# Another order around the mixer's end: block norms earlier on VectorE, query parts ahead of the last scaling, query products in halves

## The chip, the cores and the metric

The kernel runs on one core of one Trainium2 chip. TensorE (PE in the profile) multiplies, its weight loads are listed apart as PEld. VectorE (DVE), ScalarE (ACT) and GpSimd (POOL) work element by element, SyncE (SP) starts the DMAs. The engines run side by side and meet at semaphores. The metric is the device time of one execution in microseconds; lower is better.

## The reference, cut to what matters

One decoder layer for 8 sequences of 256 tokens of width 128 (2048 tokens), with a context of 1601 rows per sequence:

```python
x = x + mixer(layernorm(x))                    # state-space mixer, scan over 256 steps
x = x + attention(layernorm(x), ctx, ctx)      # 16 heads of 8, one shared key/value head, 1601 keys
x = x + experts(layernorm(x))                  # 8 experts, two per token, and a shared one
```

The change lies where the first line ends and the second begins:

```python
# end of the mixer, for each token
y = y * silu(z)
y = y * rsqrt(mean(y * y) + 1e-5) * norm_weight
x = x + y @ W_out
# start of the attention
xn = (x - mean(x)) / sqrt(var(x) + 1e-5)
q  = xn @ Wq + bq
s  = q @ k.T                                    # per head, then softmax over 1601 keys
```

## The kernel before, in words

Everything is written out by hand: each engine has its own instruction list, executed strictly in the order in which it is written, and waits on semaphores by count. There is no scheduler. A program block ends for all engines together: no engine starts the next block before every engine, SyncE's list of DMA issues included, has ended the one before.

The tokens lie as 16 tiles of 128 (two tiles per sequence). Four tiles, 512 tokens, form a token block r = 0 to 3. The program has two large blocks.

The first one holds the projections, the keys of all sequences, and then the mixer, one `body(b)` for each sequence b = 0 to 7 on each engine. In a body TensorE does `products(b)` (L1231), `turn_y(b-1)` (L1270, transposes of the gated result), `state(b)` (L1242, L1246), `project_y(b-1)` (L1278, times W_out), `turn_b(b+1)` and `turn_c(b+1)` (L1174, L1185), `outputs(b)` (L1253 to L1260) and `sum_seg(b+1)` (L1209 to L1218). VectorE does `rotate_b(b+1)` (L451 to L454, needed by `turn_b`), `mix(b)` (L969, needed by `outputs(b)`), `keep_raw(b-1)` (L991, L992: it saves the projected result and the sums of squares) and `gate_y(b)` (L978, L981, L983; L981 reads the outputs, L983 ends the gating). ScalarE does `save_yt(b-1)` (L746, needed by `project_y`), `save_state(b)` (L729 to L731, needed by `outputs(b)`), `save_btt`, `save_ctt` (L709, L714), `make_decays(b+1)` (L720, behind `sum_seg(b+1)`) and `square_y(b)` (L738, L739). GpSimd prepares the rotated C and the scaled inputs of the following sequence.

Beside it the token blocks that are done are carried on, as far as there is room:

- `mean_square(r)` on VectorE and `roots(b)` on ScalarE in bodies 3, 5 and 7 give the root mean square of block 0, 1, 2.
- `scale_block(r)` adds the scaled result to x: block 0 on VectorE in body 4 (L1018), blocks 1 and 2 on GpSimd behind its last mixer step (L598, L601).
- `variances(r)` (L1006 to L1012) gives the moments for the next norm, and `normalise_block(r)` (L1024) the norm itself: block 0 in bodies 4 and 5. Of block 1 the variances stand at the end of body 7, the norm in the second program block on GpSimd (L1899).
- The queries of block 0: `turn_normed(0)` (L1302), `make_queries(0)` (L1308), then they are split into three bfloat16 parts: `first_part` (L781, L783) and `second_part` (L787) on ScalarE, `split_queries` (L605) and `last_part` (L609) on GpSimd between and after them. SyncE writes each part to DRAM (L512, 4 DMAs for each of 3 parts) and reads them back in the layout that the scores want (L526, 6 DMAs). The first score products need them.

The second program block starts with the maxima of the first pass: 64 units (`units_first`), each a product of 512 columns on TensorE (L1949; the rests L1953) and a maximum over it on VectorE (`take_unit`, L1643), in a ring of three PSUM banks (`SLOTS`). Between the units TensorE turns the normed tokens of blocks 1, 2, 3 (`turn_normed`, L1931) and makes their queries (`make_queries`, L1937). ScalarE fills constant rows (`set_rests`, L1521 to L1524), takes the roots (L1503) and makes the query parts. Behind the units come 16 passes of scores, exponentials and weighing, in which further units run beside the scores, and then the experts.

## Time and profile before

| | us |
|---|---|
| median of 3 runs | 817.48 (816.06 to 817.59) |
| profiled execution | 816.25 |
| its span, first to last instruction | 814.4 |
| TensorE busy | 768.0 (94%) |
| VectorE busy | 681.0 (84%) |
| ScalarE busy | 571.2 (70%) |
| GpSimd busy | 137.3 (17%) |
| mean granted TensorE clock | 0.95 of 2.4 GHz |

The profile's second part cuts the span in 40 slices of 20.4 us and gives busy tenths of each engine and the granted clock:

```profile
PE   3998988679999999999999999999999999999997
DVE  6488887388999999999999999999999999655563
PEclk9998998655799999999999999999999999999999
```

From slice 12 on (about 244 us) TensorE is full; that is the long run of the passes. The change touches slices 5 to 10, roughly 117 to 215 us: bodies 4 to 7 of the mixer (body 4 starts at 111.65 us, body 7 at 144.26), the end of the first program block (the second starts at 163.5), and the 64 first units up to the first pass, which starts at 209.5. In slices 7 to 10 the clock column is at 5 to 7 and TensorE is not full.

### The profile page before, as it was taken

How to read it: one execution, taken by the hardware profiler on the slowest of the kernel's cores; microseconds unless marked ns; L12 is line 12 of the kernel's file. 1: busy time of each engine (PE TensorE's matmuls, PEld its weight loads, DVE VectorE, ACT ScalarE, POOL GpSimd, SP SyncE). 2: the span in 40 equal slices, each digit the busy share in tenths (PEclk: the TensorE clock that was granted, in tenths of full speed). 3: DMA queues.
4: the chain of work that ended last, by engine and by line, in shares of the span. 5: the costliest groups of instructions: out<-in, count | busy, mean ns of one | idle time of the engine just before them, and what ended most of it. 6: DMA issues, size and time to landing. Idle time of an engine off the chain costs nothing.

```text
span 814.4 us, 16088 instructions
## 1 busy us (share of the span) xinstructions
PE 768.0 (94%) x5972; PEld 318.1 (39%) x5972; DVE 681.0 (84%) x1382; ACT 571.2 (70%) x1145; POOL 137.3 (17%) x284
## 2 busy tenths in 40 slices
PE   3998988679999999999999999999999999999997
PEld 1665876512233333333333333333333333433545
DVE  6488887388999999999999999999999999655563
ACT  2767565442588888888888888888888888775230
POOL 4057884263200000000000000000000000000000
PEclk9998998655799999999999999999999999999999
DMA  6170000110100000000000000000000000000000
GB/s 194 71 217 2 2 2 1 26 44 19 40 10 8 19 1 17 18 1 17 2 18 17 1 20 15 2 19 2 16 20 1 16 3 1 2 2 0 14 14 27
DMA packets 20061, 18.72 MB, mean 23 GB/s; under 512 B 6920, under 2 KB 16272, under 8 KB 19984
## 3 DMA queue, kind: packets, MB, share of 16 engines
q1 hardware_dynamic: 19984, 17.70, 7.8%
q8 instruction: 48, 0.79, 0.4%
q14 instruction: 29, 0.24, 0.1%
HBM read 14.46 MB, written 2.62 MB: 21 GB/s over the span
## 4 chain that ended last, share of the span: by engine, by line
PE 76%; DVE 2%; POOL 1%; issue 0%; ACT 0%; DVEq 0%; POOLq 0%
PE PS L1997 25%; PE PS L1988 15%; PE PS L1977 14%; PE PS L1949 10%; PE PS L2087 2%; PE PS L2065 2%; PE PS L2067 2%; PE PS L2008 1%; DVE XS L1643 1%; PE PS L1937 1%; PE PS L1953 1%; PE PS L2077 1%; PE PS L2026 0%; PE PS L2044 0%; PE PS L1931 0%; POOL SCR L1899 0%
## 5 line engine op out<-in xcount | busy, mean ns | idle before, releaser
L1643 DVE TENSOR_REDUCE XS<-PS 128x1 f32<-128x512 f32 (+1 forms) x832 | 498.9, 662 | 26.0 <-PE PS L1949 23.9
L1573 ACT ACTIVATE Z<-PS 128x512 f32<-128x512 f32 x832 | 429.6, 602 | 81.3 <-PE PS L1988 79.0
L1949 PE MATMUL PS<-KSall,SCR 64*128 64x512 bf16 x768 | 262.3, 401 | 5.9 <-DMA SCR<-q_parts 3.2
L1977 PE MATMUL PS<-SCR,KSall 64*128 64x512 bf16 x832 | 233.5, 381 | 0.0
L1988 PE MATMUL PS<-SCR,XS 64*128 64x512 bf16 x832 | 230.8, 378 | 0.0
L1997 PE MATMUL PS<-Z,Vall 128*32 128x512 f32 x1664 | 221.6, 605 | 0.6 <-ACT Z L1573 0.6
L1977 PEld LDWEIGHTS PS<-SCR,KSall 64*128 64x128 bf16 x832 | 58.2, 94 | 169.6 <-ACT Z L1573 142.6
L1949 PEld LDWEIGHTS PS<-KSall,SCR 64*128 64x128 bf16 x768 | 57.9, 94 | 92.2 <-DVE XS L1643 66.3
L1988 PEld LDWEIGHTS PS<-SCR,XS 64*128 64x128 bf16 x832 | 60.0, 95 | 45.2 <-issue 0.5
L1884 POOL TENSOR_TENSOR ONall<-XS 128x32 f32<-128x32 f32 x64 | 13.3, 241 | 331.9 <-PE PS L1988 284.4
L1997 PEld LDWEIGHTS PS<-Z,Vall 128*32 128x32 f32 x1664 | 32.7, 108 | 49.0 <-ACT Z L1573 38.8
L1582 ACT ACTIVATE Z<-PS 128x512 f32<-128x512 f32 x20 | 11.9, 596 | 36.7 <-PE PS L2065 36.6
L1869 POOL CAST XS<-XS 128x16 bf16<-128x16 f32 x16 | 3.2, 198 | 178.9 <-DVE XS L1649 178.9
L2065 PE MATMUL PS<-SCR,WG 128*128 128x512 f32 x40 | 21.9, 629 | 0.0
L366 ACT ACT_TABLE_LOAD x16 | 20.5, 1283 | 1.8 <-PEq L336 1.6
L2067 PE MATMUL PS<-SCR,WU 128*128 128x512 f32 x40 | 20.4, 592 | 0.0
L720 ACT ACTIVATE SCR<-PS 128x512 f32<-128x512 f32 x16 | 8.7, 598 | 14.8 <-PE PS L1218 14.8
L1096 PE MATMUL PS<-Win,SCR 128*128 128x512 f32 x32 | 18.4, 660 | 0.5 <-ACT SCR L640 0.5
L1278 PE MATMUL PS<-Wout,SCR 128*128 128x128 f32 x64 | 10.9, 322 | 6.4 <-ACT SCR L746 6.4
L981 DVE TENSOR_TENSOR SCR<-SCR,PS 128x512 f32<-128x512 f32 x8 | 5.5, 687 | 13.6 <-PE PS L1260 13.6
L1765 DVE TENSOR_TENSOR X<-X,PS 128x512 f32<-128x512 f32 x4 | 2.8, 688 | 16.2 <-PE PS L2087 16.2
L1089 PE MATMUL PS<-CST,SCR 128*128 128x128 f32 x16 | 3.6, 311 | 13.1 <-DVE SCR L164 13.1
(267 smaller groups left out, 795.2 us busy)
## 6 DMA issues: line engine op xcount, KB each, us to landing
SCR<-in_ctx SPq DMA_DIRECT2D x8, 768.0 KB
SCR<-q_parts SPq DMA_DIRECT2D x64, 48.0 KB
q_parts<-SCR SPq DMA_DIRECT2D x36, 32.0 KB
X<-in_x SPq DMA_DIRECT2D x2, 512.0 KB, 5.0
SCR<-q_parts SPq DMA_DIRECT2D x32, 32.0 KB
out<-X SPq DMA_DIRECT2D x4, 256.0 KB, 2.3
SCR<-q_parts SPq DMA_DIRECT2D x32, 16.0 KB
SCR<-XS SPq DMA_DIRECT2D x32, 6.0 KB
```

The source lines that it names most:

```text
L366: nc.scalar.activation(warmth[:, k:k + 1], eps[:, :], function)
L1096: nc.tensor.matmul(bank(ZX[c]), xnT[b % 2][:, c, :], Win[:, 0:2 * DI], start=True, stop=True)
L1573: nc.scalar.activation(PB[(p * KT + kt) % PBUFS][:, j, :], bank(fill_bank(n)), ACT.Exp).then_inc(fill_taken, 1)
L1643: nc.vector.tensor_reduce(out, of, axis=AX.X, op=ALU.max, negate=True).then_inc(unit_taken, 1)
L1884: last = nc.gpsimd.tensor_tensor(to[:, :, :, hh, :], made, by, ALU.mult)
L1949: last = nc.tensor.matmul(bank(slot), Q[:, qt * P:(qt + 1) * P], K[:, s * 512:(s + 1) * 512], start=True, stop=True)
L1977: nc.tensor.matmul(bank(fill_bank(n)), KSall[rows, p // 2, kt * P:(kt + 1) * P], QS[p % QBUFS][rows, j // 2 * 512:(j // 2 + 1) * 512], sta ...
L1988: nc.tensor.matmul(bank(fill_bank(n)), KSR[p // 2 % 2][rows, kt * P:(kt + 1) * P], QR[p % QBUFS][rows, j // 2 * 512:(j // 2 + 1) * 512], s ...
L1997: last = nc.tensor.matmul(PS[32 * j:32 * j + 32, ACC, :], Vall[:, p // 2, kt, :], PB[(p * KT + kt) % PBUFS][:, j, :], start=kt == 0, stop= ...
L2065: nc.tensor.matmul(bank(GATE[i % 2]), WG[:, k * P:(k + 1) * P], X3T[:, tokens(q)], start=True, stop=True).then_inc(gate_made, 1)
L2067: nc.tensor.matmul(bank(UP[i % 2]), WU[:, k * P:(k + 1) * P], X3T[:, tokens(q)], start=True, stop=True).then_inc(up_made, 1)
L2087: last = nc.tensor.matmul(bank(DOWN)[:, t * D:(t + 1) * D], Hb[q % 2][:, k, t * P:(t + 1) * P], WD[:, k, :], start=k == 0, stop=k == HT - 1)
```

## The change

Five edits, all of order but the last.

- VectorE, body 4: `scale_block(0)` and `variances(0)` stand ahead of `gate_y(4)` instead of behind it.
- VectorE, body 7: it begins with `variances(1)`, which stood at its end, and ends with `normalise_block(1)`, which GpSimd did in the second program block. ScalarE's `roots(7)` takes the root for it.
- Queries of block 0: on TensorE `make_queries(0)` stands ahead of `sum_seg(7)` instead of behind it. On ScalarE `square_y(6)` goes behind `second_part(0)`, and `second_part(0)` goes behind `save_yt(6)` and `save_state(7)`. On GpSimd `last_part(0)` goes ahead of `scale_block(2)`.
- Second program block: `turn_normed(1)` follows unit 2 instead of unit 8; ScalarE does `save_normed(1)` ahead of `set_rests()`.
- `make_queries(1)`, `(2)` and `(3)` are two products of 256 columns behind two neighbouring units (12 and 13, 26 and 27, 40 and 41) instead of one of 512 columns behind unit 14, 26, 40.

```diff
@@ ScalarE, first program block
-                    square_y(b)
+                    if b < B - 2:
+                        square_y(b)
@@ roots(b)
-                    if r == 1:
-                        act.wait_ge(var_ready, 1)
-                        nc.scalar.activation(st[:, 2, 0:4], st[:, 1, 0:4], ACT.Sqrt).then_inc(var_made, 1)
+                    if r:
+                        act.wait_ge(var_ready, r)
+                        nc.scalar.activation(st[:, 2, 4 * r - 4:4 * r], st[:, 1, 4 * r - 4:4 * r], ACT.Sqrt).then_inc(var_made, 1)
@@
-                    if b == B - 2:
-                        first_part(0)
-                second_part(0)
+                first_part(0)
                 save_yt(B - 2)
                 save_state(B - 1)
+                second_part(0)
+                square_y(B - 2)
                 roots(B - 1)
@@ VectorE, first program block
-                    if not last:
+                    if last:
+                        variances(1)
+                    else:
                         rotate_b(b + 1, 1 - h)
@@
-                    gate_y(b)
                     if b == 4:
                         scale_block(0)
+                        variances(0)
+                    gate_y(b)
                     if b == 5:
                         normalise_block(0)
-                    if b in VARIANCES:
-                        variances(VARIANCES[b])
+                    if last:
+                        normalise_block(1)
@@ GpSimd, end of the first program block
                 split_queries(0)
+                last_part(0)
                 scale_block(2)
-                last_part(0)
@@ GpSimd, second program block
-                normalise_block(1)
                 normalise_block(2)
@@ TensorE, first program block
                     outputs(b, h)
+                    if b == B - 2:
+                        make_queries(0)
                     if not last:
                         sum_seg(b + 1)
@@
-                make_queries(0)
                 body(B - 1, 1, last=True)
@@ ScalarE, second program block
-                root_variance(1)
                 act.wait_ge(rms_ready, len(blocks))
                 nc.scalar.activation(rs[:, 2, NT - 4:], rs[:, 1, NT - 4:], ACT.Sqrt).then_inc(rms_made, 1)
+                save_normed(1)
                 set_rests()
                 root_variance(2)
-                save_normed(1)
@@ TensorE, second program block
-                def make_queries(r):
+                def make_queries(r, half):
...
+                    n = slice(half * TB // 2, (half + 1) * TB // 2)
+                    made = nc.tensor.matmul(bank(QB[r % 2])[:, n], WqS[:, :], xqT[:, tokens(r)][:, n], start=True, stop=True)
+                    if half:
+                        made.then_inc(q_made, 1)
@@
-                    if n == 8:
+                    if n == 2:
                         turn_normed(1)
-                    if n == 14:
-                        make_queries(1)
+                    if n in (12, 13):
+                        make_queries(1, n - 12)
```

The same instructions as rows of each engine's list. First VectorE in body 4, before; L1018 is `scale_block(0)`, L1006 to L1012 are `variances(0)`, L978 to L983 `gate_y(4)`, L451 the start of `rotate_b(6)`:

```order
L999 TENSOR_SCALAR rs<-rs 128x4
L1000 RECIPROCAL rs<-rs 128x4
L978 TENSOR_TENSOR SCR<-XS,hb 128x512
L981 TENSOR_TENSOR SCR<-SCR,PS 128x512
L983 TENSOR_TENSOR SCR<-SCR,Z 128x512
L1018 SCALAR_TENSOR_TENSOR X<-SCR,rs,X 128x128 x4
L1006 BN_STATS BS<-X 128x6 x4
L1009 BN_AGGR MV<-BS 128x2 x4
L1011 TENSOR_SCALAR st<-MV 128x4
L1012 RECIPROCAL st<-st 128x4
L451 TENSOR_TENSOR SCR<-TRIG,BCD 128x256
```

And now:

```order
L999 TENSOR_SCALAR rs<-rs 128x4
L1000 RECIPROCAL rs<-rs 128x4
L1018 SCALAR_TENSOR_TENSOR X<-SCR,rs,X 128x128 x4
L1006 BN_STATS BS<-X 128x6 x4
L1009 BN_AGGR MV<-BS 128x2 x4
L1011 TENSOR_SCALAR st<-MV 128x4
L1012 RECIPROCAL st<-st 128x4
L978 TENSOR_TENSOR SCR<-XS,hb 128x512
L981 TENSOR_TENSOR SCR<-SCR,PS 128x512
L983 TENSOR_TENSOR SCR<-SCR,Z 128x512
L450 TENSOR_TENSOR SCR<-TRIG,BCD 128x256
```

The gating has moved behind the scaling and the moments; the rotation for the next sequence still stands behind all of them.

Next ScalarE from the decays of body 6 to the end of the first program block, before; L738 and L739 are `square_y`, L781 and L783 `first_part(0)`, L787 `second_part(0)`, L746 `save_yt(6)`, L729 to L731 `save_state(7)`:

```order
L720 ACTIVATE SCR<-PS 128x512 x2
L738 ACTIVATE SCR<-SCR 128x256
L739 ACTIVATE SCR<-SCR 128x256
L781 ACTIVATE ONall<-PS,bqS 128x512
L783 CAST ONall<-ONall 128x512
L787 CAST ONall<-ONall 128x512
L746 COPY SCR<-PS 128x512
L729 COPY SCR<-PS 64x2x64
L730 COPY SCR<-PS 64x2x64
L731 COPY SCR<-PS 128x256
L366 ACT_TABLE_LOAD
```

And now (its lines in the first block are numbered one lower):

```order
L719 ACTIVATE SCR<-PS 128x512 x2
L781 ACTIVATE ONall<-PS,bqS 128x512
L783 CAST ONall<-ONall 128x512
L745 COPY SCR<-PS 128x512
L728 COPY SCR<-PS 64x2x64
L729 COPY SCR<-PS 64x2x64
L730 COPY SCR<-PS 128x256
L787 CAST ONall<-ONall 128x512
L737 ACTIVATE SCR<-SCR 128x256
L738 ACTIVATE SCR<-SCR 128x256
L366 ACT_TABLE_LOAD
```

`save_yt(6)` and `save_state(7)` now stand ahead of the second part, and the squares of sequence 6 behind it.

Last TensorE at the start of the second program block, before and then now; L1949 (now L1954) are units, L1931 (L1933) `turn_normed`, L1937 (L1940) `make_queries`:

```order
L1949 MATMUL PS<-KSall,SCR 128x512 x9
L1931 MATMUL PS<-CST,SCR 128x128 x4
L1949 MATMUL PS<-KSall,SCR 128x512 x6
L1937 MATMUL PS<-SCR,WqS 128x512
```

```order
L1954 MATMUL PS<-KSall,SCR 128x512 x3
L1933 MATMUL PS<-CST,SCR 128x128 x4
L1954 MATMUL PS<-KSall,SCR 128x512 x10
L1940 MATMUL PS<-SCR,WqS 128x256
L1954 MATMUL PS<-KSall,SCR 128x512
L1940 MATMUL PS<-SCR,WqS 128x256
```

The turn moves from behind the ninth unit to behind the third, and one unit now stands between the halves of a query product.

## Rows read from the trace of the kernel before

**Rows 1.** Chain that ended last, second block's start; start us, us, what

```profile
167.97 3.15 POOL SCR L1899 x4
```

**Rows 2.** Timeline of TensorE, bodies 5 to 7; start us, us, instruction, idle before it

```profile
123.53 1.13 PE L1278 MATMUL PS<-Wout,SCR 128*128 128x128 f32 x8 [0.39 <-ACT SCR L746]
127.91 0.63 PE L1174 MATMUL PS<-CST,SCR 128*128 128x128 f32 x4 [3.25 <-DVE SCR L454]
...
143.21 1.13 PE L1308 MATMUL PS<-ONall,WqS 128*128 128x512 f32 x2
...
149.25 2.04 PE L1278 MATMUL PS<-Wout,SCR 128*128 128x128 f32 x8 [2.49 <-ACT SCR L746]
151.08 1.81 PE L1253 MATMUL PS<-SCR 128*128 128x64 f32 x8
```

**Rows 3.** Stretches: length, busy PE, PEld, DVE, ACT, POOL, clock, DMA share, GB/s

```profile
149.20:213.70 64.50, 54.07 (x154) 20.09 (x156) 48.53 (x109) 22.22 (x42) 30.13 (x34) 0.50 0.12 31
127.90:135.06 7.16, 7.15 (x41) 6.05 (x42) 3.54 (x7) 4.33 (x8) 1.48 (x3) 0.54 0.00 0
107.62:111.65 4.03, 4.03 (x42) 3.49 (x42) 2.81 (x6) 3.34 (x6) 3.27 (x6) 1.00 0.02 4
```

**Rows 4.** Timeline of SyncE's queue, block 0's query parts and reading back

```profile
146.82 12.65 SPq L512 DMA_DIRECT2D q_parts<-ONall  x12
160.78 2.35 SPq L526 DMA_DIRECT2D SCR<-q_parts  x6
```

**Rows 5.** One line's issues on SyncE: duration ns min/median/max, first and last start

```profile
L512 SPq DMA_DIRECT2D q_parts<-ONall x12: 565/566/725, 146.8 to 158.9; - x12
```

**Rows 6.** Timeline of VectorE, bodies 4 to 7 and the block's end

```profile
119.43 0.69 DVE L981 TENSOR_TENSOR SCR<-SCR,PS 128x512 f32<-128x512 f32 x1 [1.09 <-PE PS L1260]
120.15 1.47 DVE L983 TENSOR_TENSOR SCR<-SCR,Z 128x512 f32<-128x512 f32 x1
...
125.21 0.98 DVE L451 TENSOR_TENSOR SCR<-TRIG,BCD 128x256 f32<-128x256 f32 x1
...
145.57 1.28 DVE L969 TENSOR_TENSOR SCR<-SCR,PS 128x512 f32<-128x512 f32 x2 [1.75 <-PE PS L1231]
...
156.28 0.92 DVE L983 TENSOR_TENSOR SCR<-SCR,Z 128x512 f32<-128x512 f32 x1
...
161.55 0.42 DVE L992 COPY SCR<-PS 128x256 f32<-128x256 f32 x1
```

**Rows 7.** Timeline of the start of the second block, units and norms

```profile
164.52 1.03 PE L1949 MATMUL PS<-KSall,SCR 64*128 64x512 bf16 x3 [3.23 <-DMA SCR<-q_parts]
...
180.50 1.12 PE L1931 MATMUL PS<-CST,SCR 128*128 128x128 f32 x4
...
172.85 1.89 DVE L1643 TENSOR_REDUCE XS<-PS 128x1 f32<-128x512 f32 x3 [1.96 <-PE PS L1949]
...
182.20 3.68 DVE L1643 TENSOR_REDUCE XS<-PS 128x1 f32<-128x512 f32 x6 [0.49 <-PE PS L1949]
187.33 6.07 DVE L1643 TENSOR_REDUCE XS<-PS 128x1 f32<-128x512 f32 x10 [1.45 <-PE PS L1949]
...
170.06 0.20 ACT L1503 ACTIVATE st<-st 128x4 f32<-128x4 f32 x1
```

**Rows 8.** Timeline of ScalarE, tail of body 6 and body 7

```profile
146.12 0.62 ACT L783 CAST ONall<-ONall 128x512 bf16<-128x512 f32 x1
148.00 0.62 ACT L787 CAST ONall<-ONall 128x512 bf16<-128x512 f32 x1 [1.26 <-POOL ONall L605]
148.53 0.58 ACT L746 COPY SCR<-PS 128x512 f32<-128x512 f32 x1
```

**Rows 9.** Timeline of GpSimd behind its last mixer step

```profile
138.18 1.28 POOL L601 TENSOR_TENSOR X<-X,SCR 128x512 f32<-128x512 f32 x1
...
151.62 2.57 POOL L598 TENSOR_SCALAR SCR<-SCR,rs 128x128 f32<-128x128 f32 x4 [3.65 <-ACT rs L773]
...
155.50 1.15 POOL L609 TENSOR_TENSOR ONall<-ONall 128x512 bf16<-128x512 f32 x1
```

More of the change, by code:

```diff
@@ L425, in build @@
             ROOTS = {3: 0, 5: 1, 7: 2}
-            VARIANCES = {4: 0, 7: 1}
             def rows_of(r):
@@ L1932, in turn_normed @@
                     last.then_inc(normed_turned, 1)
-                def make_queries(r):
+                def make_queries(r, half):
                     pe.wait_ge(normed_saved, r + 1)
                     after(pe, q_biased, r - 1)
-                    nc.tensor.matmul(bank(QB[r % 2]), WqS[:, :], xqT[:, tokens(r)], start=True, stop=True).then_inc(q_made, 1)
+                    n = slice(half * TB // 2, (half + 1) * TB // 2)
+                    made = nc.tensor.matmul(bank(QB[r % 2])[:, n], WqS[:, :], xqT[:, tokens(r)][:, n], start=True, stop=True)
+                    if half:
+                        made.then_inc(q_made, 1)
                 def fill_unit(n):
@@ L2126, in _ @@
                     fill_unit(n)
-                    if n == 8:
+                    if n == 2:
                         turn_normed(1)
-                    if n == 14:
-                        make_queries(1)
+                    if n in (12, 13):
+                        make_queries(1, n - 12)
                     if n == 20:
                         turn_normed(2)
-                    if n == 26:
-                        make_queries(2)
+                    if n in (26, 27):
+                        make_queries(2, n - 26)
                     if n == 36:
                         turn_normed(EARLY)
-                    if n == 40:
-                        make_queries(EARLY)
+                    if n in (40, 41):
+                        make_queries(EARLY, n - 40)
                     if n == TURN_UNIT:
```

## The prediction

> **What bounds the kernel now.** I read the slices of the page first, then the chain of waits from 140 us on, then each engine's timeline from body 4 to the first pass, and last the table of stretches for the clock. The slices show that the passes, from slice 12 on, are TensorE-bound and that the change does not enter them. So the question is only how much earlier the first pass starts.
>
> Ahead of it three stretches are bound by waits. In bodies 4 to 6 TensorE has one long wait: 3.25 us for VectorE's L454, the rotation that stands behind scaling and moments of block 0 [rows 2]. Behind it the granted clock fell: the same instructions take 7.16 us at 127.90 (clock 0.54, nearly all of it the 1.2 GHz level) and 4.03 us at 107.62 (1.00, 2.4 GHz) [rows 3]. In body 7 TensorE waits 2.49 us for L746, which stands on ScalarE behind the second query part, which itself waited 1.26 us for GpSimd [rows 2, 8]; then the clock fell again and stayed at the lower level from 149.2 to 213.7 us [rows 3]. The program block ends with SyncE: its last six issues end at 160.78 + 2.35 = 163.13, VectorE's last copy already at 161.97 [rows 4, 6]. In the second block TensorE waits for the data to 164.52, and from there VectorE bounds: 64 units of about 0.61 us each (3.68 us for 6) with holes in them. The holes are 1.96 us behind the turn of block 1 (it waits for GpSimd's norm, in the chain with 3.15 us), 0.49 us behind each of the two other turns and 1.45 us behind each of two query products; the third query product falls beside VectorE's own moments and makes none [rows 1, 7].
>
> **The change, part by part.** Times are in the trace of before.
>
> *A, body 4.* VectorE waited 1.09 us for the outputs ahead of L981 [rows 6]. Scaling and moments, about 3.7 us, now lie in front and fill that wait. They move behind nothing new, so the rotation starts up to 1.09 us sooner, at 124.1 instead of 125.21 [rows 6]. What pays for it is the gating, which ends with the start of the rotation: 124.1 instead of 120.15 + 1.47 = 121.62, 2.5 us later. Behind the gating hang, before, 123.53 - 121.62 = 1.91 us of squares and transposed copy until `project_y(4)` [rows 2, 6]; that puts it at 126.0, with 1.1 us of work, and `turn_b(6)` at 127.1 instead of 127.91: 0.8 us gained. If L983 no longer takes 1.47 us but the 0.92 of the other row, it is 1.4. I take 1.1. TensorE's idle time is not removed here, it is moved: a short hole ahead of `turn_y(4)`, 0.39 and 3.25 us become one of about 2.5 to 3 in front of `turn_y(4)`, a short one, and nearly none ahead of `turn_b(6)`. The clock can fall again or not. Falling costs 7.16 - 4.03 = 3.1 us, as before, so the change in it lies between 0 and -3.1; I take 0, because the new hole is nearest in length to the old one and to the 2.49 us that also ended in a fall.
>
> The 1.47 us of L983 stands beside GpSimd's work on the inputs. In the Trainium skill, SBUF — State Buffer, on the shared port pair, a VectorE operation with two SBUF inputs and a GpSimd operation that reads SBUF exclude each other for a whole instruction. By that rule the moved scaling (two SBUF inputs, four instructions) now meets GpSimd's rotations instead of L983, and the 0.5 us is handed from one to the other; the sum would keep 0.8 for A instead of 1.1.
>
> *B, body 7 to the block's end.* `make_queries(0)` and `sum_seg(7)` swap places; both are needed before `products(7)`, so products, turn and state keep their times and state ends at 149.25 - 2.49 = 146.76 [rows 2]. The swap brings nothing to the first part either: on ScalarE it stands behind `make_decays(7)`, which waits for the sums and is now 1.1 us later (the 1.13 of L1308). `square_y(6)`, about 1.1 us, has left that place, so `first_part(0)` ends again at 146.74 [rows 8]. The gain comes behind it. `save_yt(6)` follows at once, 0.58 us, to 147.3, and `project_y(6)` starts at 147.45 instead of 149.25: 1.8 us. TensorE's hole shrinks from 2.49 to about 0.7, so I expect the clock to hold through projection and outputs. Those took 151.08 - 149.25 = 1.8 and from 151.08 to about 155.4 (L983 at 156.28 less L981's 0.7, with hand-over) = 4.4 us at the lower level; by the ratio 4.03 / 7.16 = 0.56 they take 1.0 and 2.5, and the outputs end at 151.0 instead of 155.4.
>
> What is late next is VectorE's `keep_raw(6)`, which waits for the squares. ScalarE: state copies to 148.2 (about 0.9), `second_part(0)` to 148.9 (GpSimd's L605 is done 1.26 us behind the first part, at 148.0), squares to 150.0. So VectorE copies and does L978 to 151.3, then L981 and L983 (0.7, and 0.7 to 0.9) to 152.8, against 157.20 before [rows 6]. ScalarE's `roots(7)`, behind the squares with a table load, ends about 151.8, in time for `normalise_block(1)`, 1.6 us, which lies beside `turn_y(7)`, squares, copy and `project_y(7)`. That tail took 161.97 - 157.20 = 4.8 us, so VectorE ends at 157.6 even with the lower clock back. `variances(1)`, 1.7 us, at the start of body 7 fills the 1.75 us for which L969 waited on the products [rows 6]; its own wait, for GpSimd's L601, is over at 139.46, some 4 us ahead of it [rows 9].
>
> GpSimd: `last_part(0)` no longer stands behind `scale_block(2)`, which started at 151.62 and put it to 155.50 + 1.15 = 156.65 [rows 9]. It can run at 149.0 to 150.2. Now SyncE's own issuing is the limit: 12 DMAs of 0.566 us from 146.9 end at 153.7; then the landing as before, 160.78 less the end of the last issue at 146.82 + 12.65 = 159.47, 1.3, and six issues, 2.35: 157.4 instead of 163.13, 5.7 us sooner [rows 4, 5]. VectorE's 157.6 stands beside it. I take B = -5.6. Bounds: if the clock falls again in front of the outputs, they end at 147.45 + 1.8 + 4.4 = 153.7, the gating at 155.3 and VectorE at 160.0: B = -3.1. `scale_block(2)` behind `roots(7)` ends at 151.9 + 3.9 = 155.8, covered.
>
> *C, the units.* The data relation to the block's start stays. The turn of block 1 no longer waits for GpSimd. It now stands behind unit 2, while VectorE is still in the moments of block 2; at worst it makes the 0.49 us hole of its like: 1.96 - 0.49 = 1.5 gained. ScalarE now holds `set_rests`, some 6 us, behind `save_normed(1)`, so it starts about 3 us later; root and norm of block 2 are queued behind it. Before, the root was at 170.06, 6.6 us into the block, and the turn of block 2 at 180.50, 17 us into it [rows 7]. 10 us plus GpSimd's 3.15 is 13.3, still 2.7 us ahead of the turn (at 16). SyncE's loads behind it have more room yet.
>
> The halves: a whole product delays VectorE by 1.45 us because the ring of three units, 1.83 us, hides only that much of product (2.0), unit (0.43) and hand-over. With one unit between, TensorE has 2.0 + 2 x 0.43 against four units, 2.44; TensorE gains only the difference of 0.61 and 0.43, 0.2 us a product, since the second half comes before the ring is full again. Two products count, the one beside the moments does not: 0.4. Bounds: 0 each, if the extra instruction and its weight load eat it, and 1.4 each, if the hole went away. I take C = -1.9.
>
> The start of the first pass runs at the lower clock for a while, 4.2 us before (209.5 to 213.7 [rows 3]); depending on where the clock rises that changes by up to 1.5 us either way, central 0.
>
> Sum: -1.1 - 5.6 - 1.9 = -8.6. Against the profiled execution's 816.25 (span 814.4 and 1.85 around it) that is 807.6; against the median of 817.48 it is 808.9. The profiled one is the lower of two levels, and how often the clock falls may differ between runs. I say 808.2.
>
> **Rivals.**
>
> - *No fall of the clock in body 5.* TensorE's new holes are each shorter than 3.25 us. Against it: the 2.49 us hole also ended in a fall. 3.1 us more: 805.1.
> - *The clock falls in body 7 all the same*, ahead of the outputs. For it: ScalarE's queue still makes TensorE wait there. B is -3.1: 810.7.
> - *Full clock into the units.* If TensorE stays at 2.4 GHz, turns and products halve, the holes (0.49 twice, 1.2 twice) go and the first pass starts fast: 3.3 and about 2 us more, 802.9. Against it: the stretch from 149.2 on was busy for 54.07 of 64.50 us at the lower level and did not rise [rows 3]. In the Trainium skill, TensorE: Matmul & The Clock Gate, "What's actually happening", the throttled state is the default and activity releases it; by that rule the denser units might bring the level back in this stage, but the rows of before speak against it.
> - *Nothing, the gain is hidden.* The first scores could wait for something not sooner, the parts of block 1 in DRAM or the constant rows. Against it: SyncE's list has over 10 us of room there. 816 to 818.
> - *Slower: the clock stays down.* The hole moved ahead of `turn_y(4)` makes the clock fall there, and with the waits for ScalarE's copy in each body it does not rise again before the block ends. Body 6 to state(7), 135.06 to 146.76, 11.7 us, then takes 0.77 times more, 9.0 us, and B is -3.1: 9.0 - 1.1 - 3.1 - 1.9 = +2.9 us, 819.7 from the same base (808.2 + 8.6 = 816.8). It decides if TensorE has a wait in each stretch between 127 and 135; before it had none there, and the clock came back.
>
> **How the numbers follow.** Forecast 0.50; no fall in body 5 0.20; fall in body 7 0.15; full clock in the units 0.05; hidden 0.05; clock stays down 0.05. The likeliest, 808.2, is the time. Its own range, with A from -0.8 to -1.4, B from -4.6 to -5.7, C from -1.1 to -3.9, the two bases 1.3 apart and 1.5 for the pass's start, is 805.5 to 811. The range to 8 in 10 takes in the second and third case: 803.5 to 812.5. A measurement of this kernel tells 0.2%, 1.6 us, from no change. Faster by more: the first four cases, 0.90; within it: 0.05; slower: 0.05.
>
> **What would show it.** A: no wait for L454 worth the name ahead of `turn_b(6)`, a new one of 2 to 3 us ahead of `turn_y(4)`, and a clock dip that begins earlier or is missing. B: `last_part(0)` right behind `second_part(0)`; SyncE's 12 issues without a pause, some 6.8 us; `project_y(6)` waiting under 1 us; the second block starting about 6.5 us sooner. C: no hole of 1.96 us in the units, and still about 1.2 us in sum behind each of the last two query products. Wrong it is if a wait of SyncE for the third part remains, if VectorE waits at `variances(1)`, or if turn 2 waits for its norm.

## The result: 1.2% less, 806.4 us against 816.8

Four runs of the changed kernel gave a median of 806.42 us (805.49 to 808.45), four of the kernel before 816.77 us (815.98 to 817.59). The ratio is 0.9877, with a 95% interval from 0.9854 to 0.9899. Measured once more, the changed kernel had 806.27 us (805.65 to 806.61), 0.9868 [0.9853, 0.9884]. The forecast was 808.2 with a range from 803.5 to 812.5, so the time fell inside it and the sign was the one forecast. The terms of the sum fared worse than the sum, as the next sections show.

The profile after, first by the chain that ended last (start us, us, what), where it runs into the second program block:

```profile
143.79 0.63 ACT ONall L783
...
144.49 0.72 SPq L511
...
151.79 1.87 DMA q_parts<-ONall
...
155.68 1.76 DMA SCR<-q_parts
...
157.49 0.60 PE PS L1954
```

From the end of `first_part(0)` to the first unit this is SyncE's work and its landings, with no other engine in it: twelve issues, a landing, six issues, a landing. In the timelines of SyncE's queue, VectorE and GpSimd (start us, us, line, instruction, idle before and what ended it) the same stretch reads, against [rows 4, 6, 9]:

```profile
144.49 7.87 SPq L511 DMA_DIRECT2D q_parts<-ONall  x12
153.68 2.35 SPq L525 DMA_DIRECT2D SCR<-q_parts  x6
```

```profile
141.58 0.86 DVE L1006 BATCH_NORM_STATS2 BS<-X 128x6 f32<-128x128 f32 x4
...
143.19 1.27 DVE L969 TENSOR_TENSOR SCR<-SCR,PS 128x512 f32<-128x512 f32 x2
...
153.26 0.42 DVE L992 COPY SCR<-PS 128x256 f32<-128x256 f32 x1
```

```profile
146.37 1.16 POOL L608 TENSOR_TENSOR ONall<-ONall 128x512 bf16<-128x512 f32 x1 [0.73 <-ACT ONall L787]
```

SyncE's six last issues end at 153.68 + 2.35 = 156.03, where before they ended at 163.13 [rows 4]. VectorE is done at 153.68 and GpSimd's third part (L608) at 147.5, before SyncE asks for it. `variances(1)` (L1006 at 141.58) stands in front of L969 and neither waits.

TensorE's timeline, against [rows 2]:

```profile
123.97 0.63 PE L1273 MATMUL PS<-CST,SCR 128*128 128x128 f32 x4 [2.55 <-DVE SCR L983]
125.73 2.05 PE L1281 MATMUL PS<-Wout,SCR 128*128 128x128 f32 x8 [0.38 <-ACT SCR L745]
127.57 1.06 PE L1177 MATMUL PS<-CST,SCR 128*128 128x128 f32 x4
134.78 0.66 PE L1307 MATMUL PS<-CST,SCR 128*128 128x128 f32 x4 [0.77 <-DVE SCR L1024]
145.04 1.13 PE L1281 MATMUL PS<-Wout,SCR 128*128 128x128 f32 x8 [0.72 <-ACT SCR L745]
157.49 1.03 PE L1954 MATMUL PS<-KSall,SCR 64*128 64x512 bf16 x3 [4.49 <-DMA SCR<-q_parts]
```

The 3.25 us ahead of `turn_b(6)` (now L1177) are gone, and a hole of 2.55 stands ahead of `turn_y(4)`. `project_y(6)` waits 0.72 instead of 2.49 us. One wait is new: `turn_normed(0)` (L1307), 0.77 us, for VectorE's L1024. And three stretches of the table with the granted clock (length, busy PE, PEld, DVE, ACT, POOL, clock, DMA share, GB/s), against [rows 3]:

```profile
127.57:132.28 4.71, 4.71 (x41) 4.17 (x42) 2.03 (x4) 3.50 (x7) 2.92 (x5) 0.85 0.00 0
145.04:149.95 4.91, 3.31 (x28) 3.17 (x28) 2.50 (x6) 3.83 (x12) 2.66 (x4) 1.00 0.19 47
152.90:203.90 51.00, 44.24 (x115) 12.73 (x116) 43.20 (x92) 16.81 (x28) 22.04 (x25) 0.50 0.13 32
```

From `turn_b(6)` to `products(6)` it now takes 4.71 us at 0.85, where it took 7.16 at 0.54. The projection and outputs of sequence 6 run at 1.00, before at the lower level. The units run at 0.50 throughout, as before.

The 9.9 us between the spans (814.4 and 804.5) divide at four places that both timelines show. Starts of each, us:

| | before | after | gained in the stretch |
|---|---|---|---|
| `products(6)` | 135.06 | 132.28 | 2.78 |
| first unit | 164.52 | 157.49 | 4.25 |
| first pass | 209.52 | 201.05 | 1.44 |
| last products | 804.80 | 796.33 | 0.00 |
| length of the last products | 6.12 | 4.70 | 1.42 |

From the first pass to the last products it is 595.28 us in both. The last row is a stretch that no edit touches: 40 products behind everything that was edited, one row in each timeline:

```profile
804.80 6.12 PE L2087 MATMUL PS<-WD,XS 128*128 128x128 f32 x40 [0.83 <-DVE XS L1760]
```

```profile
796.33 4.70 PE L2092 MATMUL PS<-WD,XS 128*128 128x128 f32 x40 [0.83 <-DVE XS L1763]
```

Their granted clock is 0.76 and 1.00. The experiments found a third value, 7.43 to 7.52 us, in three kernels whose edits lie some 600 us and more ahead of them.

### The profile page after: what moved, and what is told of

It is laid out like the page before. It is cut to its first block, busy times and chain, and to the rows that moved or that the text cites. A ratio compares the mean times of both kernels' runs of the same rounds, so it can differ in the third digit from the quotient of the medians.

```text
span 804.5 us, 16100 instructions
## 1 busy us (share of the span) xinstructions
PE 760.8 (95%) x5978; PEld 313.0 (39%) x5978; DVE 681.0 (85%) x1386; ACT 570.8 (71%) x1145; POOL 133.2 (17%) x280
## 4 chain that ended last, share of the span: by engine, by line
PE 86%; DVE 5%; POOL 3%; issue 2%; ACT 1%; SPq 1%; DMA 1%; POOLq 0%; DVEq 0%; ACTq 0%
PE PS L2002 26%; PE PS L1993 16%; PE PS L1982 14%; PE PS L1954 10%; PE PS L2070 2%; PE PS L2092 2%; PE PS L2072 2%; PE PS L1099 2%; PE PS L1109 1%; PE PS L2013 1%; DVE XS L1646 1%; PE PS L1940 1%; SPq L511 1%; PE PS L1122 1%; PE PS L1958 1%
## 5 line engine op out<-in xcount | busy, mean ns | idle before, releaser
L1954 PE MATMUL PS<-KSall,SCR 64*128 64x512 bf16 x768 | 262.1, 400 | 6.5 <-DMA SCR<-q_parts 4.5
L1954 PEld LDWEIGHTS PS<-KSall,SCR 64*128 64x128 bf16 x768 | 58.0, 94 | 90.6 <-DVE XS L1646 63.6
L1887 POOL TENSOR_TENSOR ONall<-XS 128x32 f32<-128x32 f32 x64 | 13.3, 239 | 332.0 <-PE PS L1993 284.6
L719 ACT ACTIVATE SCR<-PS 128x512 f32<-128x512 f32 x16 | 8.7, 597 | 13.3 <-PE PS L1221 13.3
L1758 DVE TENSOR_TENSOR Z<-Z,PS 128x512 f32<-128x512 f32 x10 | 6.9, 687 | 8.9 <-ACT Z L1585 5.1
```

The costliest lines, as they stand in the source:

```text
L1887: last = nc.gpsimd.tensor_tensor(to[:, :, :, hh, :], made, by, ALU.mult)
L1954: last = nc.tensor.matmul(bank(slot), Q[:, qt * P:(qt + 1) * P], K[:, s * 512:(s + 1) * 512], start=True, stop=True)
```

## The experiments

Each kernel was profiled once, and one profile catches one course of the clock. So I read each by its stretches, and its median for the sum. All starts come from TensorE's timelines; the column "last products" is the length of the 40 products at the end.

| kernel | `products(4)` to `products(6)` | to first unit | to first pass | last products | median us |
|---|---|---|---|---|---|
| before | 23.41 | 29.46 | 45.00 | 6.12 | 816.77 |
| before, again | 23.67 | 29.77 | 44.97 | 6.32 | 817.56 |
| A alone | 19.86 | 29.96 | 45.00 | 7.43 | 814.36 |
| all but A | 23.43 | 24.81 | 43.59 | 6.23 | 810.96 |
| after | 20.44 | 25.21 | 43.56 | 4.70 | 806.42 |
| after, again | 19.95 | 25.33 | 43.57 | 4.70 | 806.27 |
| third part late | 19.26 | 29.70 | 43.56 | 6.26 | 811.94 |
| ScalarE's old order | 20.63 | 28.55 | 44.57 | 6.33 | 811.57 |
| whole products | 19.95 | 25.31 | 42.92 | 7.52 | 805.53 |
| halves four apart | 19.25 | 25.16 | 42.79 | 4.70 | 807.87 |
| no swap | 20.39 | 24.35 | 43.57 | 7.47 | 807.69 |
| three DMAs | 19.97 | 22.77 | 44.56 | 6.27 | 805.05 |
| three DMAs, no swap | 18.10 | 22.14 | 44.57 | 6.23 | 803.98 |
| all three edits | 18.11 | 22.16 | 43.75 | 6.33 | 803.36 |

**A alone: the kernel before with body 4's new order.**

```diff
+                    if b == 4:
+                        scale_block(0)
+                        variances(0)
                     gate_y(b)
-                    if b == 4:
-                        scale_block(0)
-VARIANCES = {4: 0, 7: 1}
+VARIANCES = {7: 1}
```

> Kernel before with edit A alone: scale_block(0) and variances(0) ahead of gate_y(4). Theory (A is small, the clock dip it moves comes back by itself): the rotation for sequence 6 ends about 0.5 us sooner and the kernel is 0.5 to 1.5 us faster on the median, with a clock dip in body 5 that starts some 3 us earlier than before and may be one step shorter. In the profile the new hole of TensorE ahead of turn_y(4) is about 2.5 us. Rival (the changed kernel's 2.8 us at the start of body 6 is A's own and does not hang on chance): 2.5 to 3 us faster.

Measured: 814.36 us (812.05 to 814.83, 6 runs), 0.9963 [0.9951, 0.9975], 3.0 us less than the 817.38 beside it. The rival won. TensorE's timeline and the stretch behind:

```profile
124.97 2.05 PE L1279 MATMUL PS<-Wout,SCR 128*128 128x128 f32 x8 [0.38 <-ACT SCR L746]
```

```profile
126.81:131.51 4.70, 4.70 (x41) 4.16 (x42) 2.04 (x4) 3.49 (x7) 2.92 (x5) 0.85 0.00 0
```

The clock still falls (2.05 us for the eight products that take 1.13 at full clock), but it is back within the next stretch, 4.70 us at 0.85 instead of 7.16 at 0.54. That alone is 2.5 us; `turn_b(6)` at 126.81 instead of 127.91 is the other 1.1. Of these 3.55 us the stretch to the first unit gives 0.5 back (29.96 instead of 29.46), and at the first pass 3.05 are left (206.47 instead of 209.52), as much as the medians show.

**All but A.** The same edit taken out of the changed kernel.

```diff
-                    if b == 4:
-                        scale_block(0)
-                        variances(0)
                     gate_y(b)
+                    if b == 4:
+                        scale_block(0)
+                        variances(0)
```

> Changed kernel with edit A taken back (gate_y(4) first again). Theory: 0.5 to 1.5 us slower than the changed kernel, so 807 to 808, about 1.1% under before; TensorE waits 3.2 us for L454 again, and the second program block starts about 1 to 2.5 us later than in the changed kernel. Rival: 2.5 to 3 us slower, 809.

Measured: 810.96 us (808.41 to 811.59), 0.9921 [0.9908, 0.9934]; that is 810.96 - 806.35 = 4.6 us more than the mean of the two medians of after, above both expectations. Not all of it is A. The first pass starts at 203.80, 2.75 and 3.28 us later than in the two profiles of after, and the last products took 6.23 us where both had 4.70. The wait is back and the whole stretch runs at half clock:

```profile
127.69 1.09 PE L1177 MATMUL PS<-CST,SCR 128*128 128x128 f32 x4 [3.10 <-DVE SCR L453]
```

```profile
127.69:135.40 7.71, 7.71 (x40) 6.60 (x42) 3.53 (x7) 4.33 (x8) 1.47 (x3) 0.50 0.00 0
```

**The kernel before, once more**, unchanged, to see whether the length of that dip is the kernel's or luck.

> The kernel before, run and profiled once more, nothing changed. In its first profile the half clock of body 5 lasted 6.8 us (128.7 to 135.5) and there was one of 3.4 us in the last products (6.1 us long instead of 4.70). Theory that the length of the first belongs to the kernel (two VectorE holes on TensorE in body 4 ahead of it): 6.8 us again, or 6.8 to 10.2, and turn_normed of body 6 waits some 3.2 us again; the time 816 to 818. Rival that this length falls by chance and the 3.0 us of the VectorE order alone were luck: 3.4 us or none at all here. Of the last products both theories say: any of 4.7, 6.2 or 7.5 us.

Measured: 817.56 us (816.2 to 818.85, 10 runs), 1.0003 [0.9991, 1.0015]. The stretch from `turn_b(6)` to `products(6)`:

```profile
127.83:135.54 7.71, 7.49 (x40) 6.60 (x42) 3.53 (x7) 4.33 (x8) 1.46 (x3) 0.50 0.00 0
```

Here the dip was longer than in the first profile. Its ends, cut by short windows (busy PE and more, then clock, DMA share, GB/s), in this profile and then in that of after:

```profile
126.00:128.00 2.00, 0.17 (x1) 0.20 (x2) 1.86 (x5) 0.00 (x0) 1.64 (x3) 0.71 0.00 0
136.00:138.00 2.00, 2.00 (x22) 1.88 (x19) 1.97 (x6) 1.80 (x6) 2.00 (x5) 0.73 0.00 0
```

```profile
125.50:126.00 0.50, 0.27 (x1) 0.54 0.00 0
128.50:129.00 0.50, 0.50 (x4) 0.55 0.00 0
```

Between these rows the clock is 0.50. A clock of 0.71 over 2 us is 1.16 us at the lower level, and so on. So the lower level lasts 10.2 us here and 3.4 us in after. By such rows it was 6.8 us in the first profile of before, 10.2 in all but A, 3.4 in nine of the eleven profiles with A, and two have no dip in body 5 at all (the last two rows of the table). The table's second column says the same: without A 23.41, 23.67 and 23.43 us in three profiles, with A 18.10 to 20.63 in eleven. The shorter dip belongs to the order on VectorE. Among the nine that have one, what differs is where it lies and the hole ahead of `turn_y(4)`, 1.76 to 2.64 us. Why two of the eleven have none the runs don't show: two profiles with a dip have the same hole as they (1.76 and 1.77 us).

**The third part late**: `last_part(0)` behind `scale_block(2)` again.

```diff
-                last_part(0)
                 scale_block(2)
+                last_part(0)
```

> Changed kernel with last_part(0) behind scale_block(2) again on GpSimd. Theory (this order carries most of B): the third part is made at 154 instead of 147.5 us, SyncE's last four issues end at 156.5, landing 1.3, six issues 2.4: the block ends at about 160.2 instead of 156.0, the kernel is 4 us slower than the changed one (810.5). Rival (VectorE's chain and the clock carry B): under 1 us slower.

Measured: 811.94 us (810.73 to 812.8), 0.9937 [0.9924, 0.995]. SyncE's queue:

```profile
143.42 12.37 SPq L511 DMA_DIRECT2D q_parts<-ONall  x12
```

To the first unit it takes 29.70 us instead of 25.21, 4.5 more: the theory holds. SyncE's twelve issues take 12.37 us again, because the last ones wait for the third part. In the profiled pair the rest is 1.6 us of the last products, less 1.2 from `products(4)` to `products(6)`, where the dip was as long (3.4 us) but the hole ahead of `turn_y(4)` 1.76 instead of 2.55 us; the medians are 5.5 apart.

**ScalarE's old order** in the tail of body 6.

```diff
+                square_y(B - 2)
                 first_part(0)
+                second_part(0)
                 save_yt(B - 2)
                 save_state(B - 1)
-                second_part(0)
-                square_y(B - 2)
```

> Changed kernel with ScalarE's old order at the tail: square_y(6) first, then both query parts, then save_yt(6) and save_state(7). Theory: project_y(6) starts at about 148 instead of 145.0, TensorE's hole is 3.6 us and the clock falls before the outputs; SyncE's chain is 1.1 us later, VectorE's chain ends at 158 to 160 instead of 153.7 and takes over: 2 to 4 us slower than the changed kernel. Rival (only SyncE's chain counts): 1.1 us slower.

Measured: 811.57 us (811.52 to 813.16), 0.9933 [0.9919, 0.9947]. TensorE at `project_y(6)`, and VectorE's last copies:

```profile
148.19 2.05 PE L1281 MATMUL PS<-Wout,SCR 128*128 128x128 f32 x8 [3.69 <-ACT SCR L745]
```

```profile
160.20 0.17 DVE L991 COPY rs<-SCR 128x2 f32<-128x2 f32 x1 [3.25 <-PE PS L1281]
```

TensorE waits 3.69 us, the projection then takes 2.05 instead of 1.13 us, and VectorE's last copies start only at 160.20, behind everything that SyncE does there (its loads end at 157.29). This is the course that the prediction feared for B, the clock falling ahead of the outputs, but 3.3 us later than in its bound: here VectorE ends 28.2 us behind `products(6)`, there it was 160.0 - 135.06 = 24.9, because `project_y(6)` now waits behind the squares and both query parts. So both releases were needed, GpSimd's for SyncE's chain and ScalarE's for VectorE's, and each alone leaves 3.3 to 4.5 us on the table.

**The changed kernel again**, as the measure for the next three.

> The changed kernel once more, as the base for the three beside it: 0.987 to 0.989 of the kernel before. Its runs should differ by where the clock falls and rises: if the theory holds that the last 1.4 us of the profiled difference came from a clock dip in the last products (4.70 against 6.12 us) and not from the change, the median stands 8.5 to 9 us under before and not 10.

Measured: 806.27 us (805.65 to 806.61), 0.9868 [0.9853, 0.9884]; its stretches repeat those of after within 0.5 us. The expectation for the median missed: it stands 11.1 us under the 817.36 beside it and not 8.5 to 9. The last products took 4.70 us again, and no profile of a kernel without A shows that value. So the short end came back with the changed kernel, though no edit asks for it; whether it hangs on the change the runs don't show.

**Whole query products** instead of halves, behind units 12, 26 and 40.

```diff
-                    if n in (12, 13):
-                        make_queries(1, n - 12)
+                    if n == 12:
+                        make_queries(1)
```

> Changed kernel with whole query products (512 columns) behind units 12, 26 and 40 instead of halves. Theory (the halves gain nothing: 2 x 1.15 us of TensorE against 2.0, and VectorE's holes are 0.59 + 0.99 against 1.45): 0.1 to 0.3 us faster than the changed kernel, holes of 1.45 us twice. The prediction's step: 0.4 us slower.

Measured: 805.53 us (803.83 to 808.74), 0.9867 [0.9845, 0.9889]: no difference in the median. In the stretch there is one, 42.92 instead of 43.56 us, more than the 0.1 to 0.3 expected. VectorE's timeline of the units, changed kernel first, then whole products:

```profile
177.53 0.69 DVE L1646 TENSOR_REDUCE XS<-PS 128x1 f32<-128x512 f32 x1 [0.59 <-PE PS L1954]
179.21 5.47 DVE L1646 TENSOR_REDUCE XS<-PS 128x1 f32<-128x512 f32 x9 [0.99 <-PE PS L1954]
```

```profile
177.65 6.07 DVE L1646 TENSOR_REDUCE XS<-PS 128x1 f32<-128x512 f32 x10 [1.45 <-PE PS L1951]
```

Halves with one unit between make holes of 0.59 + 0.99 = 1.58, a whole product one of 1.45. TensorE's rows say why. Changed kernel:

```profile
175.73 1.22 PE L1940 MATMUL PS<-SCR,WqS 128*128 128x256 f32 x2
176.88 0.60 PE L1954 MATMUL PS<-KSall,SCR 64*128 64x512 bf16 x1
```

Kernel before:

```profile
184.68 2.07 PE L1937 MATMUL PS<-SCR,WqS 128*128 128x512 f32 x2
```

From the start of a half to that of the unit behind it is 1.15 us, so two take 2.3 against the 2.0 of the whole. The holes are 0.13 us more a product. By the starts of VectorE's rows the second and the third product lose 0.24 and 0.23 us in all, since the rows grow too (a unit alone takes 0.69), and the first, beside the moments, another 0.17: together the 0.64.

**Halves four places apart**, so that the ring of scores fills between them.

```diff
-                    if n in (26, 27):
-                        make_queries(2, n - 26)
+                    if n in (26, 30):
+                        make_queries(2, (n - 26) // 4)
```

> Changed kernel with the second halves of products 2 and 3 four units behind the first (26 and 30, 40 and 44) instead of one. Theory (the ring of three units is full again after some three units, so a half alone makes a hole of 0.5 to 0.6 us or less): holes of 0.59 + 0.5 instead of 0.59 + 0.99, 0.4 us faster for each product, 0.8 in sum. Rival (each half costs its 0.8 us wherever it stands): no change.

Measured: 807.87 us (804.18 to 808.69), 0.9882 [0.9864, 0.9901]. In the profile the holes are as the theory has them, 0.59 for each of the four halves of the last two products (one row of four stands here), and the stretch takes 42.79 us, 0.8 less than after:

```profile
176.25 2.48 DVE L1646 TENSOR_REDUCE XS<-PS 128x1 f32<-128x512 f32 x4 [0.59 <-PE PS L1954]
```

The median shows nothing of it: five runs lie between 804.18 and 808.69, and a step of 1.4 us in the last products is larger than what was to be found. As a gain of the kernel's time it is not shown.

**No swap**: `make_queries(0)` behind `sum_seg(7)` again.

```diff
-                    if b == B - 2:
-                        make_queries(0)
                     if not last:
                         sum_seg(b + 1)
+                    if b == B - 2:
+                        make_queries(0)
```

> Changed kernel with make_queries(0) behind sum_seg(7) again. Theory (the swap delays the decays and with them first_part(0), which stand ahead of it on ScalarE): the first part ends at 143.5 instead of 144.4 us, SyncE's chain and the block end 0.8 us sooner, 0.8 us faster than the changed kernel. Rival (queries sooner help): 1 us slower.

Measured: 807.69 us (805.11 to 808.57), 0.9879 [0.986, 0.9898]. SyncE starts at 143.59 instead of 144.49, and the first unit comes 24.35 us behind `products(6)` instead of 25.21. SyncE's queue:

```profile
143.59 7.87 SPq L511 DMA_DIRECT2D q_parts<-ONall  x12
```

The swap itself costs 0.9 us where SyncE bounds. The profiled run gave it back in the last products, 7.47 us, 2.8 longer than in after (clock 0.61), and the median can't tell.

**Three DMAs**: in the block's end SyncE issues only the three parts that its six loads read; the other nine stand at the second block's start, ahead of the loads that need them.

```diff
-                    for b in range(TB // L):
-                        for g in range(2):
-                            sp.dma_start(q_dram[b, g, i]...
+                    sp.dma_start(q_dram[0, 0, i]...
-                sp.wait_ge(q_in_dram[0], 16 * 2 * PARTS * TB // L)
+                sp.wait_ge(q_in_dram[0], 16 * PARTS)
```

> After the change SyncE issues twelve query-part DMAs (7.9 us) and, behind their landing, six loads (2.35 us) in the block's end; the second block starts at 156.44, 2.8 us behind VectorE's last copy (153.68). Here SyncE issues only the three parts DMAs that the six loads read, and the other nine stand at the start of the second block. Theory that SyncE's chain alone sets the block's end: it shrinks by 9 x 0.66 = 5.9 us, the loads end near 150.5, and VectorE's copy (153.7) or GpSimd's end (152.9) decides instead: second block near 154.1, 2.3 us sooner, first unit 155.2 if its loads have landed, the first pass near 198.8, time near 804. Rival that the nine DMAs at the second block's start push its own loads back: the first unit waits for them longer than the 4.49 us it waits now, and the first pass starts no sooner (201) or up to 4 us later; time 806.4 to 810.

Measured: 805.05 us (803.68 to 807.73), 0.9857 [0.9838, 0.9875]. SyncE's queue, then VectorE, then TensorE:

```profile
143.85 3.65 SPq L509 DMA_DIRECT2D q_parts<-ONall  x3
148.81 2.36 SPq L522 DMA_DIRECT2D SCR<-q_parts  x6
```

```profile
153.67 0.42 DVE L989 COPY SCR<-PS 128x256 f32<-128x256 f32 x1
```

```profile
154.41 1.01 PE L1956 MATMUL PS<-KSall,SCR 64*128 64x512 bf16 x3 [1.00 <-PEq L388]
...
157.02 5.99 PE L1956 MATMUL PS<-KSall,SCR 64*128 64x512 bf16 x10 [0.56 <-DVE XS L1648]
```

The loads end at 151.17, and the block ends behind VectorE's last copy (154.09), as the theory has it. The first unit starts at once at 154.41, 0.8 us sooner than expected, since its data had landed. Of the 3.1 us against after the edit has 2.4 (22.77 instead of 25.21), the rest lies ahead of `products(6)`. And 1.0 of it goes again: the units now start while VectorE is in the block's first norms, TensorE waits 0.56 us, and the units take 44.56 instead of 43.56. The first pass starts at 198.97; 198.8 was expected. The medians, 805.05 and 806.27 to 806.42, can't tell 1.4 us.

**Three DMAs and no swap.**

> As the last, and the part of query block 0 stands again behind the sum of segment 7. With SyncE's chain off the bound, the order of these two must no longer matter for the block's end: theory says the same second-block start as with three DMAs alone within 0.3 us. Rival that the query part's place still decides: 0.9 us sooner, as it was with all twelve DMAs in the block's end.

Measured: 803.98 us (803.6 to 805.92), 0.9844 [0.9831, 0.9858]. From `products(6)` to the first unit it is 22.14 instead of 22.77 us, 0.63 less, where the theory allowed 0.3. The last turn and projection of TensorE (L1270, L1278) show where; first three DMAs alone, then without the swap:

```profile
149.47 1.08 PE L1270 MATMUL PS<-CST,SCR 128*128 128x128 f32 x4 [1.76 <-DVE SCR L980]
151.36 2.05 PE L1278 MATMUL PS<-Wout,SCR 128*128 128x128 f32 x8 [0.81 <-ACT SCR L742]
```

```profile
147.87 0.63 PE L1270 MATMUL PS<-CST,SCR 128*128 128x128 f32 x4 [1.95 <-DVE SCR L980]
149.63 1.51 PE L1278 MATMUL PS<-Wout,SCR 128*128 128x128 f32 x8 [1.13 <-ACT SCR L742]
```

The turn comes 17.83 us behind `products(6)` in the one and 17.88 in the other. So up to there the order no longer matters, as the theory has it. The difference arises behind it: the projection takes 1.51 instead of 2.05 us, since the clock fell in it and not already ahead of the turn. Whether the order moves that fall, the runs don't show. The larger part of the 2.3 us at the first unit (154.41 and 152.13) is the missing dip in body 5, 1.9 us, which no edit here asked for.

**All three edits**: the last one and the halves four places apart.

> As the last, and the halves of the query products stand four places apart (26 and 30, 40 and 44) where the holes in TensorE were 0.59 + 0.59 instead of 0.59 + 0.99 us. Theory: 0.8 us less than the last from the first unit to the first pass; with the three DMAs alone 2.3 us and this, some 3 us below the changed kernel: 803 to 804. Rival that the clock's dip in the last products swallows it: the first pass starts 3 us sooner but the time is within 1 us of 806.4.

Measured: 803.36 us (802.96 to 805.44, 5 runs), 0.9841 [0.9827, 0.9854], 13.9 us less than the kernel before beside it. The units take 43.75 instead of 44.57 us, the 0.8 expected, and the first pass starts at 196.00, 5.05 us sooner than in after; 1.9 to 2.3 of these come with the missing dip. It is the fastest version run. Against the changed kernel it was not timed on one chip; its interval only touches that of the changed kernel's second measurement (0.9853 to 0.9884).

## Why the prediction came out, and where its steps did not

**A.** The mechanism held: no wait for L454, one of 2.55 us ahead of `turn_y(4)`, a dip that begins earlier. The failed step is "I take 0" for the change in the clock. The profiles show 2.78 us to `products(6)` for the whole of A where 1.1 was forecast: 0.3 up to `turn_b(6)` (127.57 instead of 127.91), since `project_y(4)` now runs at the lower level, 2.05 us, and 2.45 behind it (4.71 instead of 7.16). The two experiments have 3.05 and 2.75 to 3.28 at the first pass. I had set the new hole beside the old ones by its length and asked only whether the clock falls. It fell; what changed is how long it stayed down, 3.4 us and not 6.8. The rival "no fall in body 5" was closer in time (805.1) with a wrong event. Nor did the kernel's first profile show the usual course: its dip was the shorter of the two seen in before.

A second part of A was under-priced. L983 took 0.69 instead of 1.47 us, and the rotation, which the prediction left as it was, shrank from 2.44 us before (L451 at 125.21 [rows 6] to L454's end at 127.65) to 1.53 (123.74 to 125.27). VectorE's and GpSimd's timelines after:

```profile
118.06 1.77 DVE L1018 SCALAR_TENSOR_TENSOR X<-SCR,rs,X 128x128 f32<-128x128 f32 x4
...
123.13 0.69 DVE L983 TENSOR_TENSOR SCR<-SCR,Z 128x512 f32<-128x512 f32 x1
123.74 0.42 DVE L450 TENSOR_TENSOR SCR<-TRIG,BCD 128x256 f32<-128x256 f32 x1
```

```profile
121.20 0.63 POOL L590 TENSOR_TENSOR SCR<-SCR,EC 128x256 f32<-128x256 f32 x1 [0.47 <-POOL SCR L589]
125.54 0.40 POOL L573 COPY SCR<-BCD 128x256 f32<-128x256 f32 x1 [3.72 <-PE PS L1249]
```

GpSimd is idle from 121.8 to 125.5, just where VectorE now gates and rotates, because its next copies wait for TensorE's L1249, which is late itself. In the Trainium skill, SBUF — State Buffer, the section on who interferes with whom lets a VectorE operation with two SBUF inputs and a GpSimd operation that reads SBUF exclude each other. The trace agrees in the direction: L983 and the rotation are shorter with GpSimd idle, and the scaling, now beside GpSimd's rotations, is longer (1.77 against 1.55 us before, 1.61 or 1.62 in most other profiles with A). But the prediction's reading, that the 0.5 us would only be handed on, missed that the neighbour moves too.

**B.** Forecast -5.6, measured 29.46 - 25.21 = 4.25 us. `project_y(6)` waits 0.72 us where 0.7 was said, the clock held through the outputs, the third part came early, and SyncE's chain sets the end. The mis-sized term is its issuing: twelve DMAs at 0.566 us make 6.8 [rows 5], but SyncE's row is 7.87 us. The pitch is the 0.57 of the instruction and 0.04 of issue, the first two take 0.72 and 0.60, and one pause of 0.44 stands in the middle of the chain; together 1.1 us. The chain also started 12.2 us behind `products(6)` and not 11.8, with the new 0.77 us wait of `turn_normed(0)` in front of it: TensorE moved up by 2.8 us, VectorE's L1024, which it waits for, by 2.0 only. In all but A the wait is missing and the stretch is 24.81 us, 0.4 less. These two are the difference: SyncE's loads end 23.75 us behind `products(6)`, where 157.4 - 135.06 = 22.34 was forecast. It was also said that VectorE's chain ends level with SyncE's, at 157.6, that is 22.54 us behind `products(6)`. In the second profile of after it ended at 22.45, as forecast, with the last projection at the lower level (2.04 us). In the first it ended at 21.40, since that projection took 1.14 and the tail from L983's end to the last copy 3.7 instead of 4.8 us. So VectorE had 1.3 to 2.35 us of slack, because SyncE's chain was longer than forecast and, in the first profile, the clock held to the end of the block. That slack is why the block's end fell at once when SyncE's DMAs were cut.

**C.** Forecast -1.9, measured -1.44, and both terms were off. With whole products the stretch is 2.08 us shorter than before, so the turn of block 1 gave 2.1 instead of 1.5: behind unit 2 it makes no hole at all, since VectorE is still in the moments. (Three edits go together in this, the norm on VectorE, the turn's place and `save_normed(1)` ahead of `set_rests()`; no run takes them apart.) The halves were to bring 0.4 and cost 0.64. The step that failed is "TensorE has 2.0 + 2 x 0.43": it kept the whole product's length for two halves, which take 2.3. The bound "0 each, if the extra instruction and its weight load eat it" was the near one, and not low enough. The turn of block 2 (L1933 at 171.56) waited for no norm, so that feared wait did not come; the sum there, 10 and 3.15, is 13.15 and not 13.3.

**The swap.** "Brings nothing to the first part" was too kind; it took 0.9 us where SyncE bounds.

**The sum** to the first pass, -2.78 - 4.25 - 1.44 = -8.47, stands beside a forecast of -8.6 because A's surplus of 1.7 covers B's lack of 1.35 and C's of 0.5. That the sum came out is luck to this extent. The remaining 1.4 us of the profiled pair is the clock in the last products, for which the sum had no term. The rival of the full clock in the units did not come, though TensorE was busy for a little more of the stretch, 44.24 of 51.00 us instead of 54.07 of 64.50: the row above has 0.50 throughout.

## What to carry to other kernels

When two engines' releases lead to one point, price both chains with their own rows, and count an issuing engine by the pitch from start to start, not by the duration of one issue. Of a dip of the clock ask how long it lasts and not only whether it comes; another place and length of the hole can keep the fall and still give much of its price back. And where the end of the kernel itself varies by 1.4 to 2.8 us, judge an edit by the stretch it touches and keep the median for the whole.

## What the hardware showed that was not expected

The same 40 products at the end of the kernel took 4.70, 6.1 to 6.3 or 7.4 to 7.5 us over fourteen profiles, at granted clocks of 1.00, 0.73 to 0.76 and 0.61, with no edit in the hundreds of us ahead of them. Kernels with the same passes had all three values. The difference of up to 2.8 us is of the size of the scatter of 3 to 5 us in the runs of one kernel, and is likely a large part of it; since only one execution of each set was profiled, that is not shown. Edits of up to 0.9 us can't be told in medians with such scatter.

A float32 product of 128x512 cut into two of 128x256 went from 2.0 to 2.3 us at the lower clock (184.68 to the unit at 186.68; twice 175.73 to 176.88).
